# Attention stage walked by pairs of key heads, with the first keys placed by TensorE (eight cores)

## The chip, the cores and the metric

The kernel runs on one Trainium2 chip, on all 8 of its cores. Each core takes four of the 32 batches and no data goes between cores. The metric is the device time of the slowest core in microseconds (us).

## The reference

The program is a chain of four blocks on `x` (32 x 56 x 256). The change touches the first one alone, a cross attention over a context of 1500 tokens:

```python
q = hidden_state @ Wq + bq              # 32 query heads of 8, four of them to each of 8 key heads
k = encoder_hidden_state @ Wk + bk      # (b, 1500, 8 heads, 8)
v = encoder_hidden_state @ Wv + bv
scores = einsum('bkgld,bksd->bkgls', q, k) / sqrt(8) + mask
attn = softmax(scores, axis=-1)
out = einsum('bkgls,bksd->bkgld', attn, v) @ Wo + bo
x = layernorm(out + hidden_state) * gamma + beta
```

After it come a recurrent block over the 56 tokens, a latent attention over the same context with an MLP, and a second recurrent block. They take more than half of the time and are the same in both kernels.

## The kernel before

`layer0` (from line 138) computes the attention for the core's four batches. Everything is arranged by hand, engine by engine, with semaphores.

*The pieces.* Keys and queries are split into three bf16 pieces each, and six products of pieces (K_PIECES, Q_PIECES) stand in the rows of `ks` and `q`: 8 dimensions x 6 slots = 48 rows for one head, two heads one above the other = 96 rows (SROWS). Three more rows (to MROWS = 99) hold the negated maximum of the scores, against ones in `ks`, so that one matmul gives score minus maximum. A tile `ks[:, j]` holds head pair j of four; 448 columns of `q` (PW) hold the 4 x 56 queries of either head.

*How pieces come to their rows.* ScalarE evacuates a 500-token chunk of K and V (`kv_evacuate`, L263), rounds it (`split_first`, L269); VectorE or GpSimd takes the rest (`split_rest`, L279), ScalarE rounds that (`split_second`, L273), and the last piece follows (`split_last`, L283). SyncE then stores the pieces to DRAM with their repetitions (`store_k`, L227) and loads them back with the rows in place (`load_k`, L235). The same is done with the queries (`store_q`, `load_q`).

*The two passes over the scores.* "Rows" (`rows`, L575) are a first pass: 128 queries against 500 keys, of which VectorE takes the maximum (`reduce_rows`, L698); a batch has NR = 14 groups of 128 queries by three chunks, 42 rows in all. A short chain on VectorE (`pieces`, L707 to L716) makes three bf16 pieces of the negated maxima; TensorE transposes them (L624), VectorE copies them (L758) and a DMA from SyncE's queue puts them into `q` (L509), for which `scores` waits (`neg_in`). The second pass (`scores`, L537) has the 128 keys of a step in the partitions and a pair of heads in the columns; ScalarE takes the exponential of two pairs at once (L666), and `values` (L556) multiplies by V in fp32, eight matmuls a step, onto one accumulator of four 32-row groups. V is transposed by TensorE (`turn_v`, L588) and copied by VectorE (L739).

*The order.* One body for each batch b walks twelve steps of 128 tokens (NT). In a step TensorE gives the scores of pairs 0 and 1, one or two rows, the scores of pairs 2 and 3, the values of the step before, and more rows. The list FRONT_UNITS sets which rows and other units (kv chunks, turns, the denominators `den` L612, the output product `out` L617) stand in which step, over three PSUM banks in turn (4, 5, 6). The rows of batch b+1 are done in body b, the first ten of batch b+2 in its last three steps (EARLY_ROWS). Bodies b = -2 and -1 hold rows only. There a filling matmul of 64 fp32 columns stands behind each row (`keep_clock`, L120).

*The front.* `early_pe` does the queries, K and V of batches 0 and 1, and waits for a flag that says whether the mask is all zeros (`flag_done`); then TensorE branches to a program with or without the mask (the data here have zeros). The 42 rows of batch 0 wait for its keys from DRAM.

## Time and profile before

| | us |
|---|---|
| median of three runs | 468.5 (462.41, 468.5, 481.42) |
| the profiled execution, device time | 462.34 |
| its span, slowest core (core 7) | 460.5 |
| spans of the other cores | 452.7 to 459.4 |
| attention block, from the start to its last values | 217.6 |
| TensorE busy in the span | 403.5 |
| VectorE / ScalarE / GpSimd busy | 240.8 / 191.9 / 70.3 |

Of the profiled execution's 462.34 us, 1.8 us lie around the span. Busy TensorE time is modelled from pipelined matmuls. Times in the rows below run from the start of the span.

### The profile page before, as it was taken

How to read it: one execution, taken by the hardware profiler on the slowest of the kernel's cores; microseconds unless marked ns; L12 is line 12 of the kernel's file. 1: busy time of each engine (PE TensorE's matmuls, PEld its weight loads, DVE VectorE, ACT ScalarE, POOL GpSimd, SP SyncE). 2: the span in 40 equal slices, each digit the busy share in tenths (PEclk: the TensorE clock that was granted, in tenths of full speed). 3: DMA queues.
4: the chain of work that ended last, by engine and by line, in shares of the span. 5: the costliest groups of instructions: out<-in, count | busy, mean ns of one | idle time of the engine just before them, and what ended most of it. 6: DMA issues, size and time to landing. Idle time of an engine off the chain costs nothing. (4 is left out here: it accounts for less than half of the span.)

```text
span 460.5 us, 7459 instructions; the slowest of 8 cores (452.7 to 460.5 us)
## 1 busy us (share of the span) xinstructions
PE 403.5 (88%) x2719; PEld 250.0 (54%) x2719; DVE 240.8 (52%) x525; ACT 191.9 (42%) x322; POOL 70.3 (15%) x99
## 2 busy tenths in 40 slices
PE   3959898999999999998789978699999959899873
PEld 2428665433343343333479946445556638699752
DVE  1328587666878778110556924355455410369541
ACT  1542003557646645878034013155545342431121
POOL 9215105002300000000101700200100010105300
PEclk9975596899999999999599979899999999999989
DMA  7958662813612100000299900210100000000000
GB/s 174 320 126 206 172 153 48 267 36 89 168 42 69 36 1 0 3 1 1 73 295 309 307 1 1 84 47 22 49 0 1 1 6 1 0 2 2 0 1 20
DMA packets 23241, 36.09 MB, mean 78 GB/s; under 512 B 6472, under 2 KB 17048, under 8 KB 22808
## 3 DMA queue, kind: packets, MB, share of 16 engines
q1 hardware_dynamic: 23198, 35.54, 27.4%
q8 instruction: 25, 0.41, 0.4%
q14 instruction: 18, 0.15, 0.1%
HBM read 29.91 MB, written 5.57 MB: 77 GB/s over the span
## 5 line engine op out<-in xcount | busy, mean ns | idle before, releaser
L698 DVE TENSOR_REDUCE part_max<-ps_a 128x1 f32<-128x500 f32 x168 | 104.5, 671 | 32.0 <-PE ps_a L575 30.5
L666 ACT ACTIVATE probs<-ps_a 128x896 f32<-128x896 f32 (+1 forms) x96 | 85.1, 916 | 44.0 <-PE ps_a L537 43.0
L575 PE MATMUL ps_a<-ks,q 96*128 96x500 bf16 (+1 forms) x192 | 67.6, 433 | 9.0 <-DMA ks<-k_scr 6.7
L537 PE MATMUL ps_a<-q,ks 99*128 99x448 bf16 (+1 forms) x192 | 52.6, 362 | 1.0 <-ACT probs L666 0.3
L556 PE MATMUL ps_a<-probs,vp 128*32 128x224 f32 (+1 forms) x768 | 46.3, 359 | 0.6 <-ACT probs L666 0.6
L575 PEld LDWEIGHTS ps_a<-ks,q 96*128 96x128 bf16 (+1 forms) x192 | 20.0, 123 | 39.7 <-DVE part_max L698 14.9
L2114 DVE CUSTOM_DVE_ANT_0 f_masked<-ps_c,f_mp 112x432 f32<-112x432 f32 x32 | 18.2, 605 | 29.5 <-PE ps_c L1966 29.5
L556 PEld LDWEIGHTS ps_a<-probs,vp 128*32 128x32 f32 (+1 forms) x768 | 20.0, 109 | 24.1 <-issue 16.3
L257 PE MATMUL ps_a<-ctx_t,wkv 128*128 128x500 f32 x48 | 26.3, 692 | 4.5 <-DMA ctx_t<-in_ctx_t 4.0
L120 PEld LDWEIGHTS ps_a<-wkv 128*128 128x128 f32 x104 | 27.0, 273 | 5.2 <-issue 2.7
L537 PEld LDWEIGHTS ps_a<-q,ks 99*128 99x128 bf16 (+1 forms) x192 | 16.7, 102 | 22.6 <-ACT probs L666 8.1
L120 PE MATMUL ps_a<-wkv 128*128 128x64 f32 x104 | 24.1, 325 | 0.0
L263 ACT ACTIVATE kv_t<-ps_a,bkv 128x500 f32<-128x500 f32 x12 | 7.9, 675 | 38.7 <-PE ps_a L257 38.7
L2088 ACT ACTIVATE f_probs<-f_masked,f_neg_max 112x432 f32<-112x432 f32 x32 | 20.6, 647 | 5.4 <-DVE f_neg_max L2114 5.4
L746 DVE RECIPROCAL den_inv<-ps_a 128x224 f32<-128x224 f32 x4 | 6.2, 1558 | 26.1 <-PE ps_a L612 26.1
L2079 ACT ACTIVATE f_probs_t<-ps_c 108x448 f32<-108x448 f32 x16 | 8.7, 544 | 25.0 <-PE ps_c L1977 24.8
L279 POOL TENSOR_TENSOR k_rest<-kv_t,k_piece 64x1500 f32<-64x1500 f32 x3 | 9.1, 3023 | 63.0 <-ACT k_piece L269 63.0
L257 PEld LDWEIGHTS ps_a<-ctx_t,wkv 128*128 128x128 f32 x48 | 9.9, 222 | 15.8 <-issue 13.1
L1966 PE MATMUL ps_c<-f_kt,f_q_two 32*112 32x432 f32 x64 | 15.7, 565 | 2.4 <-issue 1.6
L765 POOL TENSOR_TENSOR o_n<-o_raw,den_inv 128x224 f32<-128x224 f32 x4 | 2.6, 656 | 95.5 <-DVE den_inv L746 95.5
L1977 PEld LDWEIGHTS ps_c<-ident,f_probs 112*108 112x108 f32 x128 | 12.1, 132 | 9.0 <-issue 8.3
L113 ACT ACT_TABLE_LOAD x11 | 14.1, 1283 | 6.7 <-PEq L2304 5.8
(296 smaller groups left out, 641.0 us busy)
## 6 DMA issues: line engine op xcount, KB each, us to landing
ctx_t<-in_ctx_t SPq DMA_DIRECT2D x3, 1500.0 KB, 11.1
ks<-k_scr SPq DMA_DIRECT2D x24, 187.5 KB, 3.6
kept_mlp_w<-in_mlp_w SPq DMA_DIRECT2D x2, 1024.0 KB, 8.8
k_scr<-k_piece SPq DMA_DIRECT2D x6, 281.2 KB, 4.7
ctx_t<-in_ctx_t SPq DMA_DIRECT2D x3, 500.0 KB, 7.3
mask<-in_mask SPq DMA_DIRECT2D x1, 1500.0 KB, 16.6
k_scr<-k_piece SPq DMA_DIRECT2D x8, 187.5 KB, 5.1
c_context<-in_ctx_t SPq DMA_DIRECT2D x4, 375.0 KB, 3.3
```

The costliest lines, as they stand in the source:

```text
L113: act.activation(warm[:, 1:2], warm[:, 0:1], func).then_inc(done, 1)
L120: pe.matmul(out, held, moving, start=True, stop=True)
L257: mm = pe.matmul(ps[:, bank, 0:SC], wkv[:, k], ctx_t[n % 2][:, k, chunk(c)], start=(k == 0), stop=(k == KC - 1))
L537: mm = pe.matmul(out, ks[par][0:MROWS, 2 * pair + i, at], q[b][0:MROWS, 2 * pair + i], start=True, stop=not with_mask)
L556: mm = pe.matmul(ps[32 * j:32 * j + 32, ACC, 0:QW], lhs, probs[t % 2][0:rows, j // 2, j % 2, h], start=(t == 0 and h == 0), stop=(t == NT ...
L575: mm = pe.matmul(out, q[n][0:SROWS, j, cols], ks[which][0:SROWS, j, chunk(c)], start=True, stop=not with_mask)
L666: act.activation(probs[t % 2][0:n, pair].rearrange("p i h n -> p i (h n)"), ps[0:n, bank:bank + 2, 0:PW], ACT.Exp).then_inc(probs_done, 1)
L698: dve.tensor_reduce(part_max[:, r, c:c + 1], ps[:, bank, 0:SC], AX_X, ALU.max).then_inc(row_read, 1)
L1966: pe.matmul(ps[0:2 * L, ROW[u % 2], 0:TF], q_two[which][own, k].rearrange("p h l -> p (h l)"), kt[which][own, k], start=True, stop=True).t ...
L1977: mm = pe.transpose(ps[0:VT, TURN[k], i * 2 * L:(i + 1) * 2 * L], probs[par][:, 4 * k + i, t * VT:(t + 1) * VT], ident[0:2 * L, 0:2 * L])
L2088: act.activation(probs[1 - par][:, u], masked[:, u % 4], ACT.Exp, scale=-1.0, bias=neg_max[1 - par][:, u:u + 1], accum_out=row_sum[1 - par ...
L2114: dve.tensor_tensor_reduce(out=masked[:, u % 4], in0=ps[0:2 * L, ROW[u % 2], 0:TF], in1=mp[1 - par][:], scale=1.0, scalar=-NEG_BIG, op0=AL ...
```

## The change

A stage is now half a batch: s = 2b + p, where p picks a *pair of key-head pairs* (two tiles of `ks`, NR = 7 groups of 128 queries, 21 rows). There are eight stages of twelve steps. In a step TensorE gives one unit of scores (two matmuls), one or two rows, four value matmuls and then any other unit; before, a step had twice all that. `values` runs over the four 32-row groups of the accumulator once in a step, and two stages of a batch add to the same accumulator. `probs` has four buffers of one unit in place of two of two.

The negated maxima are made, transposed and stored once for each stage (eight times in place of four, each half as large), in step 9, and the DMA is issued by ScalarE (`store_neg`) behind the exponential of that step, where SyncE did it before.

For batch 0, pair p = 0, keys and queries come to their rows without DRAM: TensorE multiplies the pieces by 0/1 matrices (`place_k`, `place_q`, two more loads), and ScalarE and VectorE copy them from PSUM (`key_casts`, `key_copies`). The pieces of chunk 2 are made and placed behind the first rows. The other pair of batch 0 still takes the way through DRAM. Stores are three DMAs in place of six. The mask comes in two halves, one looked at by VectorE, the other by ScalarE, ahead of the last chunk of batch 0's context.

K and V of batch 1 are projected in stage -1 at steps 8, 9 and 10, after the last row of stage 0; ScalarE and GpSimd split them chunk by chunk. K and V of batches 2 and 3 are projected in stages 0/1 and 2/3. Eight rows of the next stage are done in a stage's last four steps. Nine matmuls on a constant tile `dense` stand at TensorE's start, one and five ahead of the placings, and 256 bf16 columns of it behind the rows from the eighth on, in stage -1. The program without the mask now stands first behind the branch. Layouts of the weights follow the new order of heads.

```diff
 PW = 2 * QW
-NR = NJ * PW // P
+NR = 7
+FILL = 256
 ROWS = NR * NKV
-UNITS = NT * NJ // 2
+STAGES = 2 * B
 TURN_TILES = NT // 2
...
+PROBS = 4
+KV_STEPS = ((0, 3), (0, 7), (1, 1))
+FIRST_KV_STEPS = (8, 9, 10)
+MID_STEP = (1, 4)
...
 
 
-EARLY_ROWS = 10
-ROWS_AT = {9: 3, 10: 4, 11: 3, 0: 4, 1: 4, 2: 3, 3: 4, 4: 4, 5: 4, 6: 4, 7: 4, 8: 1}
-OTHERS_AT = {1: [("den", -1, 0)], 2: [("turn", 1, 0), ("turn", 1, 1)], 3: [("kv", 3, 0)], 4: [("out", -1, 0)],
-             5: [("kv", 3, 1)], 8: [("kv", 3, 2)]}
+EARLY_ROWS = 8
+ROWS_AT = (2, 2, 1, 2, 1, 2, 2, 1, 2, 2, 2, 2)
+FIRST_ROWS_AT = (2, 2, 1, 2, 1, 2, 2, 1, 0, 2, 3, 3)
+EARLY_STEP = 8
 NEG_STEP = 9
 
...
+def others_at(s, t):
+
+    b = s // 2
+    if s < -1:
+        return []
+    if s % 2 == 0:
+        kinds = {1: [("den", b - 1, 0)], 5: [("out", b - 1, 0)]}
+    else:
+        kinds = {10 if s == -1 else 2: [("turn", b + 1, 0), ("turn", b + 1, 1)]}
+    if s == -1:
+        chunks = [("kv", 1, FIRST_KV_STEPS.index(t))] if t in FIRST_KV_STEPS else []
+    else:
+        chunks = [("kv", b + 2, KV_STEPS.index((s % 2, t)))] if (s % 2, t) in KV_STEPS else []
+    return chunks + kinds.get(t, [])
...
+            sp.dma_start(place_k[:].rearrange("p r j m -> p (r j m)").bitcast(I32), a["place_k"]).then_inc(place_in, 16)
+            sp.dma_start(place_q[:].rearrange("p r j h m -> p (r j h m)").bitcast(I32), a["place_q"])\
+              .then_inc(place_in, 16)
+            sp.dma_start(ctx_t[0][:, :, chunk(1)], ctx_view[0][:, :, chunk(1)]).then_inc(ctx_first[1], 16)
+            for g in range(PAIRS):
+                sp.dma_start(mask[:, g], a["mask0"][:, g]).then_inc(mask_in[g], 16)
+            sp.dma_start(ctx_t[0][:, :, chunk(2)], ctx_view[0][:, :, chunk(2)]).then_inc(ctx_first[2], 16)
+            sp.dma_start(ident[:], a["ident"]).then_inc(ident_in, 16)
             sp.dma_start(ctx_t[1][:], ctx_view[1]).then_inc(ctx_in, 16)
-            sp.dma_start(mask[:], a["mask0"]).then_inc(mask_in, 16)
-            store_q(sp, 0)
-            sp.wait_ge(split_done, 1)
-            store_k(sp, 0, PARTS_IN[0])
+            sp.dma_start(mask_sel[:], a["mask_sel"]).then_inc(sel_in, 16)
...
+            sp.dma_start(ks[1][SROWS:MROWS].rearrange("p j s -> p (j s)").bitcast(I32), a["ones_b"]).then_inc(ones_in, 16)
+            for b in range(1, B):
+                for p in range(2):
+                    load_q(sp, b, p)
+            sp.wait_ge(kv_mm, NKV)
+            sp.wait_ge(ctx_in, 16)
+            sp.dma_start(ctx_t[0][:], ctx_view[2]).then_inc(ctx_in, 16)
+            sp.wait_ge(split_done, splits(1))
...
+        def place_keys(pe, c):
+
+            pe.wait_ge(split_done, c + 1)
+            if c == 2:
+                pe.wait_ge(k_place_act, 1)
+                pe.wait_ge(k_place_dve, 1)
+            for j in range(2):
+                for r in range(3):
+                    mm = pe.matmul(ps[:, PLACE_BANKS[c][j], 0:SC], place_k[:, r, j], k_piece[:, r, chunk(c)],
+                                   start=(r == 0), stop=(r == 2))
+            mm.then_inc(k_place_mm, 1)
+
...
+            keep_clock(pe, ps[:, ACC, 0:512], dense[:, 0:P], dense[:], 9)
             pe.wait_ge(loaded, 48)
             query_rows(pe, 0)
+            query_rows(pe, 1)
...
-                kv_chunk(pe, 1, c, EARLY_KV[1][c])
+            pe.wait_ge(kv_read, 1)
+            keep_clock(pe, ps[:, FRONT[0], 0:512], dense[:, 0:P], dense[:], 1)
+            place_keys(pe, 0)
+            keep_clock(pe, ps[:, FRONT[0], 0:512], dense[:, 0:P], dense[:], 5)
+            place_keys(pe, 1)
+            kv_chunk(pe, 0, 2, FRONT[0])
+            pe.wait_ge(abs_done, 1)
...
+        def key_copies(dve, c):
+
+            dve.wait_ge(k_place_mm, c + 1)
+            dve.tensor_scalar(ks[0][:, 1, chunk(c)], ps[0:MROWS, PLACE_BANKS[c][1], 0:SC], ones_rows[0:MROWS], None,
+                              ALU.add)\
+               .then_inc(k_place_dve, 1)
...
+        def store_neg(act, m):
+
+            act.wait_ge(negt_done, m + 1)
+            n, p = divmod(m, 2)
+            act.dma_start(q[n][SROWS:MROWS, p], neg_t[:]).then_inc(neg_in, 16)
 
...
-            def values(n, t, which):
-
+            def values(m, t):
+
+                n, half = divmod(m, 2)
                 _, rows = tokens(t)
-                if t == 0:
+                unit = NT * m + t
+                if t == 0 and half == 0:
                     pe.wait_ge(vt_read, 2 * (n + 1))
                     if n > 0:
                         pe.wait_ge(acc_read, n)
-                pe.wait_ge(probs_done, UNITS * n + 2 * (t + 1))
-                for h in range(2):
-                    for j in range(NJ):
-                        lhs = vp[which][0:rows, t].rearrange("p k c -> p (k c)")[:, 64 * j + 16 * h:64 * j + 16 * h + 32]
-                        mm = pe.matmul(ps[32 * j:32 * j + 32, ACC, 0:QW], lhs, probs[t % 2][0:rows, j // 2, j % 2, h],
-                                       start=(t == 0 and h == 0), stop=(t == NT - 1), skip_group_check=True)
...
-                        rows(n, i, n % 2, bank)
-                        if b < 0:
-
-                            keep_clock(pe, ps[:, Q_BANKS[-1], 0:HALF], wkv[:, 0], wkv[:, 0, 0:HALF], 1)
+                        rows(n, i, bank)
+                        if s == -1 and n == 0 and i >= NR:
+                            keep_clock(pe, ps[:, Q_BANKS[-1], 0:FILL], dense[:, 0:P], dense[:, 0:FILL], 1)
+                        if n == 0 and i == NR:
+                            place_keys(pe, 2)
...
-                    if t == KV_STEPS[0] and b >= -1:
-                        act.wait_ge(vt_mm, 2 * (b + 2))
-                        act.wait_ge(split_done, splits(b + 1))
-                    if t in KV_STEPS:
-                        c = KV_STEPS.index(t)
-                        kv_evacuate(act, n, c, kv_t[nx], banks["kv", c])
-                    if t == KV_STEPS[-1]:
+                if t == NEG_STEP and there("neg", s + 1):
+                    store_neg(act, s + 1)
+                if s == -1:
+                    if t in FIRST_KV_STEPS:
+                        c = FIRST_KV_STEPS.index(t)
+                        kv_evacuate(act, 1, c, kv_t[1], banks["kv", 1, c])
+                        act.wait_ge(kv_read, NKV + c + 1)
+                        split_first(act, 1, chunk(c), NKV + c + 1)
+                        if c > 0:
+                            split_second(act, chunk(c - 1), NKV + c)
+                    if t == NT - 1:
+                        split_second(act, chunk(NKV - 1), 2 * NKV)
+                n = b + 2
```

Three places in the order of instructions follow. The first is TensorE around the end of the first maxima, before: the last kv chunk, the transposed maxima (L624), then the rows of batch 1 with their fillers, up to the first scores (L537).

```order
L257 MATMUL ps_a<-ctx_t,wkv 128x500 [waits ctx_in,row_read]
L257 MATMUL ps_a<-ctx_t,wkv 128x500
L624 MATMUL ps_a<-identb,neg_piece 42x128 [waits chain,identb_set,row_read]
L575 MATMUL ps_a<-ks,q 128x500 [waits q_in1,k_in0,row_read]
L120 MATMUL ps_a<-wkv 128x64
L575 MATMUL ps_a<-ks,q 128x500 [waits kv_read]
L120 MATMUL ps_a<-wkv 128x64
L575 MATMUL ps_a<-ks,q 128x500 [waits negt_done]
...
L575 MATMUL ps_a<-ks,q 128x500 [waits row_read]
L120 MATMUL ps_a<-wkv 128x64
L537 MATMUL ps_a<-q,ks 128x448 [waits ones_in,kv_read,k_in2,neg_in]
L537 MATMUL ps_a<-q,ks 128x448
```

And the same place now: L666 are rows, L144 fillers, L290 kv chunks, L717 the transposed maxima, L679 the turn of V, L622 scores.

```order
L666 MATMUL ps_a<-ks,q 128x500 [waits row_read]
L144 MATMUL ps_a<-dense 128x256
L290 MATMUL ps_a<-ctx_t,wkv 128x500 [waits ctx_in,row_read]
L290 MATMUL ps_a<-ctx_t,wkv 128x500
L717 MATMUL ps_a<-identb,neg_piece 21x128 [waits chain,identb_set,row_read]
L666 MATMUL ps_a<-ks,q 128x500 [waits q_in0,k_in1,row_read]
L666 MATMUL ps_a<-ks,q 128x500 [waits kv_read]
L290 MATMUL ps_a<-ctx_t,wkv 128x500 [waits ctx_in,negt_done]
...
L666 MATMUL ps_a<-ks,q 128x500 [waits kv_read]
L290 MATMUL ps_a<-ctx_t,wkv 128x500 [waits ctx_in,row_read]
...
L666 MATMUL ps_a<-ks,q 128x500 [waits vt_read] x2
L622 MATMUL ps_a<-q,ks 128x448 [waits k_place_dve,k_place_act,neg_in]
L622 MATMUL ps_a<-q,ks 128x448
```

The three kv chunks and the turn of V have moved in behind the first maxima, ahead of the first scores. Eight rows stand there in place of ten, without fillers.

The second is one step of TensorE well inside a body, before: rows L575, scores L537, values L556.

```order
L537 MATMUL ps_a<-q,ks 128x448 [waits probs_done]
L537 MATMUL ps_a<-q,ks 128x448
L575 MATMUL ps_a<-ks,q 128x500 [waits row_read] x2
L537 MATMUL ps_a<-q,ks 128x448 [waits probs_done]
L537 MATMUL ps_a<-q,ks 128x448
L556 MATMUL ps_a<-probs,vp 32x224 [waits probs_done]
L556 MATMUL ps_a<-probs,vp 32x224 x7
L575 MATMUL ps_a<-ks,q 128x500 [waits row_read] x2
```

And now, two steps: scores L622, rows L666, values L642.

```order
L622 MATMUL ps_a<-q,ks 128x448 [waits probs_done]
L622 MATMUL ps_a<-q,ks 128x448
L666 MATMUL ps_a<-ks,q 128x500 [waits row_read]
L642 MATMUL ps_a<-probs,vp 32x224 [waits probs_done]
L642 MATMUL ps_a<-probs,vp 32x224 x3
L622 MATMUL ps_a<-q,ks 128x448 [waits probs_done]
L622 MATMUL ps_a<-q,ks 128x448
L666 MATMUL ps_a<-ks,q 128x500 [waits row_read] x2
L642 MATMUL ps_a<-probs,vp 32x224 [waits probs_done]
L642 MATMUL ps_a<-probs,vp 32x224 x3
```

The values stand in two blocks of four in place of one of eight, each behind rows and no longer behind scores.

The third is ScalarE from the first maxima to the fifth exponential, before: kv evacuation L263, first and second piece L269 and L273, exponentials L666.

```order
L263 ACTIVATE kv_t<-ps_a,bkv 128x500 [waits kv_mm] x2
L269 ACTIVATE k_piece<-kv_t 64x1500 [waits k_out,kv_read]
L273 ACTIVATE k_piece<-k_rest 64x1500 [waits rest_done]
L666 ACTIVATE probs<-ps_a 128x896 [waits score_mm] x4
L666 ACTIVATE probs<-ps_a 128x896 [waits score_mm,pv_mm] x4
```

And now: the same three are L296, L302 and L306, the DMA of the maxima L596, exponentials L752.

```order
L302 ACTIVATE k_piece<-kv_t 64x500 [waits k_out,kv_read]
L596 DMA q<-neg_t 3x7x128 [waits negt_done]
L296 ACTIVATE kv_t<-ps_a,bkv 128x500 [waits kv_mm]
L302 ACTIVATE k_piece<-kv_t 64x500 [waits k_out,kv_read]
L306 ACTIVATE k_piece<-k_rest 64x500 [waits rest_done]
L296 ACTIVATE kv_t<-ps_a,bkv 128x500 [waits kv_mm]
L302 ACTIVATE k_piece<-kv_t 64x500 [waits k_out,kv_read]
L306 ACTIVATE k_piece<-k_rest 64x500 [waits rest_done] x2
L752 ACTIVATE probs<-ps_a 128x896 [waits score_mm] x4
L296 ACTIVATE kv_t<-ps_a,bkv 128x500 [waits kv_mm,split_done,vt_mm]
```

Behind the DMA seven operations on batch 1's K and V stand ahead of the first exponential; batch 2's evacuations come between the exponentials.

## Rows read from the trace of the kernel before

**Rows 1.** Windows of core 7: span; busy PE, PEld, DVE, ACT, POOL; clock; DMA.
```profile
31.50:52.00 20.50, 20.02 (x84) 16.32 (x84) 16.69 (x26) 2.91 (x2) 7.55 (x4) 0.50 0.78 211
...
78.70:121.00 42.30, 41.93 (x321) 16.54 (x321) 29.34 (x53) 27.53 (x32) 5.43 (x3) 0.95 0.43 131
121.00:158.00 37.00, 35.58 (x312) 14.15 (x310) 29.71 (x53) 21.85 (x26) 2.21 (x2) 1.00 0.28 62
158.00:193.00 35.00, 33.42 (x303) 13.27 (x299) 22.24 (x41) 21.86 (x27) 0.66 (x1) 1.00 0.04 10
193.00:217.60 24.60, 23.04 (x244) 8.99 (x244) 1.97 (x2) 19.49 (x25) 0.66 (x1) 1.00 0.01 1
217.60:460.50 242.90, 207.74 (x1299) 155.54 (x1299) 114.69 (x298) 79.88 (x193) 33.70 (x74) 0.95 0.19 58
```

**Rows 2.** Timeline of TensorE inside the second body: start, duration, line, tiles, count.
```profile
141.55 0.60 PE L575 MATMUL ps_a<-ks,q 96*128 96x500 bf16 x2
141.98 0.54 PE L537 MATMUL ps_a<-q,ks 99*128 99x448 bf16 x2
142.36 0.74 PE L575 MATMUL ps_a<-ks,q 96*128 96x500 bf16 x3
143.04 0.55 PE L537 MATMUL ps_a<-q,ks 99*128 99x448 bf16 x2
143.52 0.96 PE L556 MATMUL ps_a<-probs,vp 128*32 128x224 f32 x16
144.42 0.38 PE L575 MATMUL ps_a<-ks,q 96*128 96x500 bf16 x1
```

**Rows 3.** Page, costliest groups: busy, mean ns, idle before and its releaser.
```profile
L698 DVE TENSOR_REDUCE part_max<-ps_a 128x1 f32<-128x500 f32 x168 | 104.5, 671 | 32.0 <-PE ps_a L575 30.5
```

**Rows 4.** Windows of core 7 with the granted clock (after POOL).
```profile
26.00:31.50 5.50, 0.00 (x0) 0.03 (x1) 0.02 (x1) 1.85 (x4) 1.45 (x1) 0.73 0.85 209
56.00:58.00 2.00, 2.00 (x14) 1.51 (x12) 1.59 (x3) 0.68 (x1) 0.00 (x0) 1.00 0.74 88
73.00:74.00 1.00, 1.00 (x5) 0.92 (x6) 1.00 (x3) 0.00 (x0) 1.00 (x1) 0.50 0.00 0
```

**Rows 5.** Timeline of TensorE: kv chunks, a pause, and behind the later branch.
```profile
9.64 7.84 PE L257 MATMUL ps_a<-ctx_t,wkv 128*128 128x500 f32 x12 [2.78 <-DMA ctx_t<-in_ctx_t]
...
52.73 3.43 PE L257 MATMUL ps_a<-ctx_t,wkv 128*128 128x500 f32 x4 [1.21 <-DMA ctx_t<-in_ctx_t]
...
67.80 1.94 PE L257 MATMUL ps_a<-ctx_t,wkv 128*128 128x500 f32 x4
...
71.34 0.37 PE L575 MATMUL ps_a<-ks,q 96*128 96x500 bf16 x1 [1.00 <-DMA ks<-k_scr]
...
297.68 1.69 PE L1991 MATMUL ps_c<-c_context,kept_c_kv_w 128*128 128x432 f32 x4 [1.50 <-issue]
```

**Rows 6.** Timelines of ScalarE, VectorE and SyncE's queue in the front.
```profile
13.41 0.68 ACT L263 ACTIVATE kv_t<-ps_a,bkv 128x500 f32<-128x500 f32 x1 [4.98 <-PE ps_a L257]
...
78.80 0.92 ACT L666 ACTIVATE probs<-ps_a 128x896 f32<-128x896 f32 x1 [2.27 <-PE ps_a L537]
...
16.13 0.67 DVE L283 TENSOR_TENSOR k_piece<-k_rest,k_piece 64x500 bf16<-64x500 f32 x1 [0.69 <-ACT k_piece L273]
...
70.63 0.85 SPq L509 DMA_DIRECT2D q<-neg_t  x1
```

**Rows 7.** DMA issues: count, size of one, median us to landing.
```profile
ctx_t<-in_ctx_t SPq DMA_DIRECT2D x3, 1500.0 KB, 11.1
...
k_scr<-k_piece SPq DMA_DIRECT2D x8, 187.5 KB, 5.1
...
q<-q_scr SPq DMA_DIRECT2D x8, 84.0 KB, 3.3
```

**Rows 8.** Waits from 121 to 158 us: total, times, longest.
```profile
PEld ps_a L575 <- DVE part_max L698: 4.6, 13, 0.5
...
PEld ps_a L556 <- issue: 4.1, 11, 0.4
```

More of the change, by code:

```diff
@@ L64, in front_order, with there @@
+def there(kind, n):
+    if kind in ("row", "neg"):
+        return 0 <= n < STAGES
+    return 0 <= n < B
 def front_order():
     units = []
-    late, early = iter(range(EARLY_ROWS, ROWS)), iter(range(EARLY_ROWS))
-    for t in range(NT):
-        off, rows = (2, early) if t >= NEG_STEP else (1, late)
-        mine = [("row", off, next(rows)) for _ in range(ROWS_AT[t])]
-        if t == NEG_STEP:
-            units.append((t, 0, "neg", 1, 0))
-        others = OTHERS_AT.get(t, [])
-        units.append((t, 0) + mine[0])
-        units += [(t, 1) + row for row in mine[1:2]]
-        units += [(t, 2) + unit for unit in others]
-        units += [(t, 2) + row for row in mine[2:]]
@@ L78, in front_order @@
-    return units
+    for s in range(-2, STAGES + 1):
+        late, early = iter(range(EARLY_ROWS, ROWS)), iter(range(EARLY_ROWS))
+        for t in range(NT):
+            m, rows = (s + 2, early) if t >= EARLY_STEP else (s + 1, late)
+            count = (FIRST_ROWS_AT if s == -1 else ROWS_AT)[t]
+            mine = [(s, t, 0, "row", m, next(rows)) for _ in range(count)]
+            if t == NEG_STEP:
+                mine.insert(0 if s == -1 else 1, (s, t, 0, "neg", s + 1, 0))
+            units += mine
+            units += [(s, t, 1) + unit for unit in others_at(s, t)]
@@ L81 @@
+    return [unit for unit in units if there(*unit[3:5])]
 FRONT_UNITS = front_order()
@@ L570, in rows @@
[L570 to L576 removed]
+                            pe.wait_ge(sel_in, 16)
@@ new lines, in rows @@
+                    if u % NR == 0:
+                        pe.wait_ge(k_place_act, c + 1)
+                        pe.wait_ge(k_place_dve, c + 1)
+                elif u == 0:
+                    pe.wait_ge(k_in[half], 32 * (n + half))
+                    pe.wait_ge(q_in[n], 32 if n == 0 else 64)
+                for j in range(i * P // PW, ((i + 1) * P - 1) // PW + 1):
+                    first, last = max(i * P, j * PW), min((i + 1) * P, (j + 1) * PW)
+                    out = ps[first - i * P:last - i * P, bank, 0:SC]
+                    mm = pe.matmul(out, q[n][0:SROWS, half, first:last], ks[n % 2][0:SROWS, 2 * half + j, chunk(c)],
+                                   start=True, stop=not with_mask)
@@ L630, in pe_body @@
                 front(t, 0)
+                if t == 0 and there("row", s - 1):
+                    values(s - 1, NT - 1)
+                if t > 0 and there("row", s):
+                    values(s, t - 1)
                 front(t, 1)
[L632 to L649 removed]
```

537 lines of the change are left out of this document (282 added, 255 removed).

## Prediction

> **What bounds the kernel now.** I read the table by stage first [rows 1]. The attention block ends at 217.6 us and leaves 242.9 us that the change doesn't touch. Inside the block there are three regimes. Up to 78.7 us no exponential is taken: the time goes to the rows and maxima of batch 0 and the first ten rows of batch 1, at a mean granted clock of 0.50 from 31.5 to 52 us. From 78.7 to 193 us three bodies take 42.3, 37.0 and 35.0 us with TensorE busy nearly all of it (41.93, 35.58 and 33.42 us) and ScalarE and VectorE free for a fifth or more. The last body, which has no rows, takes 24.6 us. So behind the first exponential a row costs what it adds on TensorE: (37.0 - 24.6 - 0.9 for the turn of V) / 42 = 0.27 us. The timeline of a step says the same [rows 2]: between 141.55 and 144.42 us four rows take 0.43 + 0.68 = 1.11 us of start-to-start time, 0.28 each. Ahead of the first exponential a row costs more, since VectorE reads it in 0.67 us [rows 3] and nothing else fills TensorE. This is the lever of the change: rows moved from the front into the bodies are cheaper by half or more.
>
> **The first exponential: when do the rows start?** Before, they start at 31.5 us, 5.5 us after TensorE had fallen idle [rows 4], because keys had to come back from DRAM. In the changed kernel they hang on a chain. The first context chunk is there at 9.64 us [rows 5]. A kv chunk takes 3.43 us at 1.2 GHz and 1.94 at 2.4 [rows 5]. Evacuation and three pieces of a 500-token chunk took 13.41 to 16.80 us, so 3.4 us [rows 6]. The placed queries are copied inside the first such chain, which I take as 0.6 us (between 0 and two such copies, 1.3). Chunk 1 repeats the 3.4 us. Placing is six 500-column matmuls, 0.21 us each by the pitch of two rows [rows 2] or twice that at half clock: 1.3 to 2.5. Then come the kv chunk that was put behind (1.9 to 3.4), its evacuation 0.7, the flag 0.2, and the branch, which later in the program left TensorE without work for 1.5 us [rows 5]. At full clock that is 9.6 + 1.9 + 3.4 + 0.6 + 3.4 + 1.3 + 1.9 + 0.7 + 0.2 + 1.5 = 24.5 us, at half 9.6 + 3.4 + 3.4 + 0.6 + 3.4 + 2.5 + 3.4 + 0.7 + 0.2 + 1.5 = 28.7. I take 27.
>
> **From there to the first exponential.** 21 rows in place of 42 at 0.67 us are 14.1 us, and VectorE has three further operations of 0.67 among them (two pieces of chunk 2 and its copy), 16.1 in all. Placing chunk 2 stands in TensorE's queue behind the eighth row and is partly bare, up to 2.5: 16 to 18.5, I take 17.5, so the maxima are complete at 44.5. Behind them stand three kv chunks of batch 1 (3.4 + 1.9 + 1.9, or 5.8 at full clock; the first hides the 1 us chain of the maxima), eight rows at 0.4 = 3.2, the turn 0.9, the transposed maxima 0.2, waits for evacuations and copies 0.7: 10.8 to 12.3, I take 12. With 0.5 for the first scores that is 57.0 us. Adding all lower and all upper ends gives 52 and 60. Before it is 78.8 [rows 6]. Gain in the front: **21.8 us**.
>
> For batch 1's rows the other pair's keys come through DRAM: its pieces are complete at about 33 (27, four reductions and two pieces at 0.67, and ScalarE's two roundings), three stores and two loads at 5.1 and about 4 us [rows 7] land it near 44, and it is asked for at 48 to 49. That is hidden, with 4 us to spare.
>
> **What comes back behind the first exponential.** Batch 2's K and V were projected in the front and now stand in stages 0 and 1: 3 x 1.94 = **+5.8**. 52 rows were ahead of the first exponential, now 29: 23 x 0.28 = **+6.4**. Four more maxima, each with a transposition and a chain: **+1**. ScalarE has the second piece of batch 1's last chunk ahead of its first exponential, and must wait for GpSimd's two subtractions for it: 0 to 3, I take **+1.5**. In the first body the mean clock was 0.95 over 42.3 us [rows 1]. The kv chunks that now stand just ahead of it are what raised the clock to 1.00 by 56 us [rows 4], so **-2.1**.
>
> The step itself: the values stand in two blocks of four matmuls and each block has a switch to fp32 weights. Scores ahead of rows cost 0.38 us, ahead of values 0.48 [rows 2], so one more switch a step costs 0.1; the bare wait of the weight load ahead of values is at most 0.4 (4.1 us over 11) [rows 8]. 48 more switches are +4.8, with 19 as the upper end. Against it: rows bunch four in a step between two value blocks, and TensorE waits 4.6 us a body for VectorE there [rows 8]; now there are two rows in each half step of 1.4 us against 1.2 us of VectorE. Up to 4.6 x 3 = 13.8 can come back, and I take one third of it, 4.6. Net **0**, ends -9 and +14.
>
> The delivery of the maxima: before, it had three steps of 2.75 us to come, now three of 1.4 = 4.2. The transposition and copy are done 1.3 us into step 9. A load of 84 KB from SyncE's queue lands in 3.3 us [rows 7], so it comes 4.6 us after the step's start: 0.4 late, seven times, less where a stage has other units: **+2**. The issue takes 0.85 us [rows 6], now of ScalarE's queue, and the exponential of the next step stands behind it; with 0.92 us for one [rows 6] in steps of 1.4 it has 0.5 us of slack in each, so nothing more is added. The ends are 0 and, with the 5.1 us of a store of k_scr [rows 7], 7 x 2.2 = 15. The Trainium skill, DMA: Bandwidth & Descriptors, section Anatomy of one DMA, says that a fixed part of about 2 us, mostly the receipt of the write, doesn't shrink with size, so that halving the 10.5 KB saves nothing and each of the eight deliveries pays in full. By that figure delivery would come 3.3 us into the 4.2 us (an estimate from that page) and the +2 would be 0. The rows here show only larger transfers.
>
> **Sum.** 462.3 - 21.8 + 5.8 + 6.4 + 1.0 + 1.5 - 2.1 + 0 + 2.0 = **455.1 us**, against the profiled execution's 462.34 (span 460.5 and 1.8 around it). It is 7 us or 1.6% faster. The profiled one is the fastest of the three shown, and their median is 468.5; taken as a median, the changed kernel could read up to 6 us above my number, and the range holds that.
>
> **Rivals.**
> *A: the clock stays at 2.4 GHz through the front.* For it: nine early matmuls, fillers ahead of the placings, and a gap of 2 to 3 us before the rows where it was 5.5. Against it: TensorE waited 1.00 us ahead of 71.34 [rows 5], and at 73 us the clock was at 0.50 [rows 4]. Then the first exponential comes at 52 to 53, 4.5 us sooner, and with the half of the waits I charged (2 us) it is 448.5.
> *B: the feed is late, so that the early start turns into waiting.* SyncE issues twelve loads of queries ahead of batch 2's context. That context would be issued at about 50 and land 11.1 us later [rows 7], at 61; the first kv chunk of stage 0 asks for it at 61 to 62. Batch 1's keys are complete at about 61, stored and loaded by about 74, and asked for at step 8 of stage 0, about 74. If both are late by 3 to 4 us, 455 + 7 = 462: no gain. For it: no slack in either. Against it: SyncE has nothing else to do then.
> *C: slower, by the delivery of the maxima.* If ScalarE's DMA lands in 5.1 us or the steps shrink below 1.4, every stage begins with TensorE waiting 2.2 us: +15 - 2 = 468.5. It decides from a wait of 1.4 us a stage (7 us eaten), and by over 2% only from 3.7 us. For it: seven such places and a margin of zero. Against it: nothing of that size was that slow in rows 7 on a quiet queue.
> *D: the split value blocks cost the full 0.4 us each*, +14: 469. The wait of the weight load was hidden behind running matmuls before, so I give it little.
>
> **How the numbers follow.** The forecast case has 0.46 and its own range is 451 to 459; a third of it lies below 453.1, which is 2% under (about what a measurement of this kernel can tell from no change). A has 0.27, nearly all of it faster by over 2%. B has 0.15 (same). C has 0.08 and D 0.04, of which two thirds lie within 2% and one third beyond. That gives faster 0.43, same 0.49, slower 0.08 with a little on either side for what I don't see. The range, 443 to 469, reaches from A's early end to C and D.
>
> **What would show it.** In the changed profile: the first rows at 24.5 to 28.7 us, the first exponential at 57 (52 to 60), half-batch stages of about 18.5 us (21 where they hold two kv chunks), a last one of 12, the attention block's last values at about 210. Each stage's first scores should wait 0 to 1 us for the DMA of the maxima. The prediction is wrong if the first exponential comes after 62, if the steps take over 1.5 us with rows in them, if TensorE waits for ctx_t or ks over 3 us in stage 0, or if the 243 us behind the block move.

## The result and the profile after

The changed kernel takes 471.6 us (median of four runs, 470.85 to 473.2) against 465.5 (459.5 to 481.4) for the kernel before; the ratio is 1.0236, 95% interval 1.0165 to 1.0307. It leaves out executions in which the cores of one die ran longer at a lower clock, so it isn't the quotient of the medians. The kernel is slower by about 2.4%, where 455.1 was forecast, and outside the range of 443 to 469. The profiled execution took 473.2 us, its span is 471.4 on core 2.

The windows by stage of core 2 answer to [rows 1]. Columns as there.

```profile
31.50:50.90 19.40, 18.33 (x68) 7.07 (x67) 15.47 (x31) 6.14 (x11) 5.05 (x5) 0.83 0.76 158
50.90:76.70 25.80, 20.50 (x145) 6.89 (x144) 14.44 (x28) 11.96 (x15) 2.86 (x3) 0.98 0.77 207
76.70:103.60 26.90, 24.54 (x162) 7.92 (x161) 15.27 (x30) 14.16 (x16) 6.06 (x2) 0.82 0.21 44
103.60:132.50 28.90, 28.90 (x165) 9.60 (x163) 16.20 (x29) 12.47 (x15) 0.66 (x1) 0.78 0.35 91
132.50:155.30 22.80, 20.02 (x163) 7.04 (x161) 15.22 (x31) 14.12 (x15) 6.06 (x2) 1.00 0.25 52
...
175.00:193.30 18.30, 18.12 (x159) 6.28 (x157) 15.23 (x31) 11.04 (x13) 0.00 (x0) 1.00 0.01 3
...
224.70:471.40 246.70, 211.51 (x1299) 157.43 (x1299) 114.72 (x298) 79.94 (x193) 33.36 (x74) 0.92 0.20 57
```

The first exponential is at 50.9 us instead of 78.8. Stages 0 to 7 start at 50.9, 76.7, 103.6, 132.5, 155.3, 175.0, 193.3 and 211.0 us. Stages with the same work differ: 1 and 3 each hold one kv chunk and a turn of V, and take 26.9 and 22.8 us; stage 5, without the chunk, takes 18.3. The clock column tells part of it, 0.82 in stage 1 and 0.78 in stage 2. The attention block ends at 224.7 against 217.6, although it began its exponentials 28 us sooner. The unchanged rest takes 246.7 against 242.9.

TensorE's timeline in the front answers to [rows 5], the granted clock to [rows 4].

```profile
9.89 1.92 PE L290 MATMUL ps_a<-ctx_t,wkv 128*128 128x500 f32 x4 [0.18 <-DMA ctx_t<-in_ctx_t]
...
24.40 0.79 PE L666 MATMUL ps_a<-ks,q 96*128 96x500 bf16 x3 [1.84 <-issue]
...
40.04 1.94 PE L290 MATMUL ps_a<-ctx_t,wkv 128*128 128x500 f32 x4
...
49.73 0.54 PE L622 MATMUL ps_a<-q,ks 99*128 99x448 bf16 x2
```

```profile
24.40:28.00 3.60, 2.08 (x8) 0.97 0.12 44
28.00:38.00 10.00, 9.42 (x27) 0.50 0.65 133
...
40.00:50.00 10.00, 9.22 (x36) 1.00 0.78 146
```

The first two kv chunks run at full clock (1.92 and 1.94 us, not 3.43), the rows start at 24.40 and all 21 have run by 40.0, though ten of these us were at half clock. The three chunks of batch 1 behind them have the full clock again.

A step of a half-batch stage is called a half step from here on. Inside a body ([rows 2]) a half step with two rows has a pitch of 1.42 us, 179.56 to 180.98:

```profile
179.56 0.55 PE L622 MATMUL ps_a<-q,ks 99*128 99x448 bf16 x2
179.95 0.59 PE L666 MATMUL ps_a<-ks,q 96*128 96x500 bf16 x2
180.46 0.59 PE L642 MATMUL ps_a<-probs,vp 128*32 128x224 f32 x8
180.98 0.55 PE L622 MATMUL ps_a<-q,ks 99*128 99x448 bf16 x2
```

Where the time goes is in the waits of TensorE behind the first exponential, and in the timeline at the first of them (in brackets the idle time ahead of the row):

```profile
PE ps_a L622 <- DMA q<-neg_t: 8.5, 3, 4.2
PE ps_a L666 <- issue: 1.0, 1, 1.0
PE ps_a L666 <- DVE part_max L794: 0.9, 5, 0.2
```

```profile
70.90 0.58 PE L642 MATMUL ps_a<-probs,vp 128*32 128x224 f32 x8
75.70 0.93 PE L622 MATMUL ps_a<-q,ks 99*128 99x448 bf16 x2 [4.22 <-DMA q<-neg_t]
76.43 1.04 PE L666 MATMUL ps_a<-ks,q 96*128 96x500 bf16 x2
```

Three waits make up the 8.5 us: 4.22 us ahead of stage 1, 2.14 ahead of stage 2 and 2.10 ahead of stage 4. They are for the DMA that brings the negated maxima into the last rows of the queries. Stages 3, 5, 6 and 7 don't wait. Just ahead of stages 1, 2 and 4, in the last half steps of stages 0, 1 and 3, SyncE's bulk transfers are in flight: batch 3's context and the late loads, issued from 62.3 to 64.3 us; the stores of batch 2's pieces, at 94.8; those of batch 3's, at 146.8. The DMA rows by queue (packets, MB, share of 16 engines) show what this does. ScalarE issues the maxima of stage 1 at 68.48 us, and those of stage 3, where nothing else is in flight, at 128.93. In the next fence q1 is SyncE's queue and q10 ScalarE's; the first line is the stretch 68.5 to 72.6 us, the next two 72.6 to 75.3, the last 130.2 to 130.6.

```profile
q1 hardware_dynamic: 450, 1.47, 103.3%
...
q1 hardware_dynamic: 122, 0.64, 65.1%
...
q10 hardware_dynamic: 24, 0.01, 1.0%
...
q10 hardware_dynamic: 24, 0.01, 6.6%
```

In the first stretch the 16 engines move 450 packets of the bulk, and none of the 24 of the maxima. These move between 72.6 and 75.3 us, until the bulk ends. The 24 for stage 3 move 1.4 us after their issue, within 0.2 us. In the trace's single packets, on all eight cores and ahead of all three stages, the last one of the maxima ended within 1.0 us of the end of the bulk, whenever that was.

On core 2 the first two of these pauses are paid a second time. Its clock behind the first and the second pause, and behind the third:

```profile
75.70:90.00 14.30, 14.30 (x76) 0.65 0.00 1
102.50:117.00 14.50, 14.32 (x55) 0.53 0.68 181
154.70:160.00 5.30, 5.30 (x41) 1.00 0.82 172
```

TensorE is busy all the time. The share of the clock that is lost, times the length of the window, is 14.3 x 0.35 = 5.0 and 14.5 x 0.47 = 6.8 us: 11.8 in all, an estimate of what the clock cost. Behind the third pause nothing was lost on this core. At two levels, 1.0 and 0.5, that is 10 us at half clock behind the first pause and 14 behind the second.

### The profile page after: what moved, and what is told of

Same layout as the page of the kernel before. It is cut to its first block and busy times, and to the rows that moved or that the text cites. A ratio compares the mean times of both kernels' runs of the same rounds, so it can differ in the third digit from the quotient of the medians.

```text
span 471.4 us, 7435 instructions; the slowest of 8 cores (462.0 to 471.4 us)
## 1 busy us (share of the span) xinstructions
PE 416.1 (88%) x2679; PEld 229.4 (49%) x2679; DVE 249.7 (53%) x559; ACT 196.2 (42%) x332; POOL 67.2 (14%) x103
## 5 line engine op out<-in xcount | busy, mean ns | idle before, releaser
L752 ACT ACTIVATE probs<-ps_a 128x896 f32<-128x896 f32 x96 | 87.4, 914 | 58.3 <-PE ps_a L622 57.2
L666 PE MATMUL ps_a<-ks,q 96*128 96x500 bf16 (+1 forms) x192 | 61.6, 413 | 6.4 <-DVE part_max L794 3.0
L622 PE MATMUL ps_a<-q,ks 99*128 99x448 bf16 x192 | 55.7, 373 | 8.5 <-DMA q<-neg_t 8.5
L642 PE MATMUL ps_a<-probs,vp 128*32 128x224 f32 (+1 forms) x768 | 58.6, 378 | 1.4 <-ACT probs L752 0.8
L666 PEld LDWEIGHTS ps_a<-ks,q 96*128 96x128 bf16 (+1 forms) x192 | 17.4, 105 | 35.5 <-DVE part_max L794 12.1
L642 PEld LDWEIGHTS ps_a<-probs,vp 128*32 128x32 f32 (+1 forms) x768 | 15.4, 110 | 38.5 <-issue 27.5
L622 PEld LDWEIGHTS ps_a<-q,ks 99*128 99x128 bf16 x192 | 12.5, 101 | 44.2 <-issue 28.6
L290 PE MATMUL ps_a<-ctx_t,wkv 128*128 128x500 f32 x48 | 26.3, 676 | 0.3 <-DMA ctx_t<-in_ctx_t 0.2
L296 ACT ACTIVATE kv_t<-ps_a,bkv 128x500 f32<-128x500 f32 x12 | 8.1, 675 | 29.4 <-PE ps_a L290 29.4
L312 POOL TENSOR_TENSOR k_rest<-kv_t,k_piece 64x500 f32<-64x500 f32 (+1 forms) x5 | 9.4, 1887 | 68.1 <-ACT k_piece L302 68.1
L2077 PE MATMUL ps_c<-ident,f_probs 112*108 112x112 f32 x128 | 15.8, 265 | 0.5 <-ACT f_probs L2188 0.5
L2101 PE MATMUL ps_c<-kept_c_kv_w,c_context 128*108 128x256 f32 x64 | 15.3, 382 | 0.0
L1566 POOL TENSOR_TENSOR b_rs<-b_rt,b_state 128x224 f32<-128x224 f32 x16 | 10.5, 658 | 28.9 <-DVE b_state L1440 28.5
```

What stands on the lines that cost most here:

```text
L290: mm = pe.matmul(ps[:, bank, 0:SC], wkv[:, k], ctx_t[n % 2][:, k, chunk(c)], start=(k == 0), stop=(k == KC - 1))
L622: mm = pe.matmul(out, ks[par][:, 2 * p + j, at], q[b][:, p, j * PW:(j + 1) * PW], start=True, stop=not with_mask)
L642: mm = pe.matmul(ps[32 * c:32 * c + 32, ACC, 0:QW], lhs, probs[unit % PROBS][0:rows, j, h], start=(t == 0 and half == 0), stop=(t == NT - ...
L666: mm = pe.matmul(out, q[n][0:SROWS, half, first:last], ks[n % 2][0:SROWS, 2 * half + j, chunk(c)], start=True, stop=not with_mask)
L752: act.activation(probs[unit % PROBS][0:n].rearrange("p h j n -> p h (j n)"), ps[0:n, bank:bank + 2, 0:PW], ACT.Exp).then_inc(probs_done, 1)
L2077: mm = pe.transpose(ps[0:VT, TURN[k], i * 2 * L:(i + 1) * 2 * L], probs[par][:, 4 * k + i, t * VT:(t + 1) * VT], ident[0:2 * L, 0:2 * L])
```

## The experiments

All ratios are to the kernel before, measured on the same chip. "Body" below is the time from a core's first exponential to its last copy of the outputs (before 137.3 us, changed 170.0, means over the eight cores of the profiled execution). Line numbers shift by a few in the variants.

**Hold the bulk back.** Two waits are added on SyncE's queue, none taken away.

```diff
+            sp.wait_ge(neg_in, 32)
             for dst, src in ((bo, a["bo"]), (x_nat, a["x_nat"]), (wo, a["wo"]), (den_sel, a["den_sel"])):
...
                 sp.wait_ge(k_in[1], 32 * (b + 1))
+                sp.wait_ge(neg_in, 16 * (s + 2))
                 store_k(sp, b % 2)
```

> SyncE holds its bulk transfers back until the negated maxima of the next stage have landed: batch 3's context with the late loads (in stage 0), and the stores of batch 2's and batch 3's K pieces (in stages 1 and 3). Theory 1 (the maxima's DMA is late because the bulk transfers of SyncE occupy the same DMA engines when it is issued): the three waits of TensorE for q<-neg_t, 8.5 us in the changed kernel, fall below 1.5 us in all, the half clock after each of them (about 10 us lost) goes too, and the block ends about 15 us sooner: 453 to 459 us. Rival 2 (ScalarE's queue or the completion of its DMA is slow by itself): the waits stay at 8.5 us and the time at 471. Rival 3 (the two value blocks a step cost the time): waits may go, but the time falls by no more than the 8.5 us, to 463, with no change of the clock.

Measured: 454.6 us, ratio 0.9858 (0.979 to 0.9926). No core waits for q<-neg_t any more but core 7, 0.8 us once. Stages 0 and 1 of core 2:

```profile
51.50:73.20 21.70, 20.11 (x146) 1.00 0.57 131
73.20:93.90 20.70, 20.02 (x163) 1.00 0.43 122
```

They take 21.7 and 20.7 us, against 25.8 and 26.9, at full clock. The body is 155.0 us; core 4, whose clock fell at 67 us, has 158.5, and the others 153.8 to 155.0. Two more waits on the queue that nobody needed in a hurry turn a kernel that is 2.4% slower into one that is 1.4% faster.

**Wait or clock?** The pauses are kept, and filled with dense matmuls.

```diff
+PAUSE_FILL = {1: 17, 2: 8, 4: 8}
...
                 if t == 0:
+                    if s in PAUSE_FILL:
+                        pe.wait_ge(probs_done, unit - 1)
+                        keep_clock(pe, ps[:, 2 * (unit % 2), 0:512], dense[:, 0:P], dense[:], PAUSE_FILL[s])
                     pe.wait_ge(neg_in, 16 * (s + 1))
```

> The waits stay, but TensorE spends them on 17, 8 and 8 dense matmuls of 512 columns (3.6, 1.7 and 1.7 us at full clock) ahead of the first scores of stages 1, 2 and 4. If the half clock after the pauses is a loss of its own (theory 1's second part), the granted clock stays at 1.00 behind the first two pauses and the block ends some 8 to 10 us sooner: 462 to 465 us, with 8.5 us of wait and filler still there. If the clock falls for another reason (the load of all cores together), the granted clock falls at the same places or elsewhere and the time is 471 or more.

Measured: 463.7 us, ratio 1.0049 (1.0013 to 1.0085). The timeline ahead of stage 1, and the window of stage 0:

```profile
72.12 3.84 PE L145 MATMUL ps_a<-dense 128*128 128x512 bf16 x17
76.64 0.55 PE L626 MATMUL ps_a<-q,ks 99*128 99x448 bf16 x2 [0.68 <-DMA q<-neg_t]
```

```profile
51.00:77.30 26.30, 23.99 (x163) 1.00 0.73 191
```

The maxima still come at 76.6 us, but the clock stays at 1.00 on all cores. The body is 162.1 us: 7.1 more than with the bulk held back, which is the waits alone, and 7.9 less than in the changed kernel, which is the clock. So half of the damage on the mean core was clock; on the slowest it was more by the estimate above, 11.8 us against 8.5.

**Queue or engines?** The maxima are issued from SyncE's queue.

```diff
                 store_k(sp, b % 2)
+                store_neg(sp, s + 1)
                 sp.wait_ge(k_out, STORED * (b + 3))
...
-                if t == NEG_STEP and there("neg", s + 1):
-                    store_neg(act, s + 1)
+                if t == NEG_STEP and s == -1:
+                    store_neg(act, 0)
```

> The seven DMAs of the negated maxima behind the first are issued from SyncE's queue in place of ScalarE's. Theory 1 (bulk traffic on the shared DMA engines): stages 1, 2 and 4 still wait, 2 to 5 us each, since the bulk is ahead of it on the same engines; stages 3, 5, 6 and 7 don't wait: about 471 us. Rival 2 (ScalarE's queue): no wait over 1 us in any stage, and about 455 to 460 us.

Measured: 471.7 us, one run. Waits of core 7:

```profile
PE ps_a L626 <- DMA q<-neg_t: 8.3, 3, 4.5
```

The same waits at the same three places; on core 0 the first is only 0.3 us, as it came to its first exponential 1.6 us later than the others. In this variant the maxima stand behind the bulk in one and the same queue, so it shows that moving them helps nothing. That ScalarE's queue isn't slow by itself is shown by the first experiment, where ScalarE still issues them and the waits are gone.

**Which transfer does it?** The two added lines of the first experiment, one at a time: first the wait ahead of the late loads and the context, then the one ahead of the stores.

> Of the two holds of x1_hold_bulk only the first: batch 3's context and the late loads wait in SyncE's queue for the maxima of stage 1; the stores of K's pieces go out at once. Theory 1: the wait of 4.2 us ahead of stage 1 goes, those of 2.1 us ahead of stages 2 and 4 stay, and with half of the lost clock back the time is 461 to 465 us. If instead the two kinds of traffic only matter together, all three waits go or all stay.

> Only the second hold: the stores of batch 2's and 3's K pieces wait for the maxima of stages 2 and 4; batch 3's context goes out as in the changed kernel. Theory 1: the wait ahead of stage 1 stays at 3.8 to 4.5 us, the other two go, and the time is 460 to 466 us.

Measured: 472.2 us with the context held, 461.5 with the stores held, one run each. The waits were as expected: in the first, core 0 waits 3.4 us in two places; in the second, seven cores wait 3.6 to 4.6 us in one, core 6 4.5.

```profile
PE ps_a L623 <- DMA q<-neg_t: 3.4, 2, 1.8
PE ps_a L667 <- issue: 2.1, 1, 2.1
```

```profile
PE ps_a L623 <- DMA q<-neg_t: 4.5, 1, 4.5
```

So each transfer makes its own wait. But the time of the first missed: seven cores have spans of 452.5 to 460.5 us, core 0 has 470.4. Its clock was at 0.50 from 70 to 80 us with no wait for the maxima there. What stands ahead is another pause, 2.1 us put down to issue, at 66 us: the rows of batch 1, whose keys come back from DRAM (rival B of the prediction). In the changed kernel that wait is 0.7 to 1.6 us over the cores.

**One half step more for the maxima.**

```diff
-ROWS_AT = (2, 2, 1, 2, 1, 2, 2, 1, 2, 2, 2, 2)
-EARLY_STEP = 8
-NEG_STEP = 9
+ROWS_AT = (2, 2, 2, 2, 1, 2, 2, 1, 2, 2, 2, 1)
+EARLY_STEP = 7
+NEG_STEP = 8
```

The table of stage -1, FIRST_ROWS_AT, gets the same row counts up to half step 6, and its maxima stay in half step 9.

> The maxima of each stage but the first are complete one half step earlier, and their transposition and DMA stand at half step 8 in place of 9: 1.4 us more for the delivery. Theory 1: the waits of 4.2, 2.1 and 2.1 us fall by 1.4 each, to 2.8, 0.7 and 0.7, the clock stays up behind the last two, and the time falls by 4 to 9 us: 462 to 468. Rival 3 (value blocks): waits fall as well, but no more than 4 us come back.

Measured: 466.5 us, ratio 1.0108 (1.0038 to 1.0178). The time is as expected, the way to it is not: the waits for the maxima went down to 0.7 us or less in all, and the earlier rows of batch 1 ran into their keys, 2.9 to 4.0 us over the cores. On core 6:

```profile
PE ps_a L666 <- issue: 4.0, 1, 4.0
...
PE ps_a L622 <- DMA q<-neg_t: 0.5, 2, 0.3
```

**The queries behind the keys.** SyncE loads batch 2's and 3's queries behind batch 1's keys; in the changed kernel alone, and on top of the paired values (below).

```diff
-            for b in range(1, B):
-                for p in range(2):
-                    load_q(sp, b, p)
+            for p in range(2):
+                load_q(sp, 1, p)
...
                 load_k(sp, 1, p)
+            for b in range(2, B):
+                for p in range(2):
+                    load_q(sp, b, p)
```

> The changed kernel with only the queries of batches 2 and 3 loaded behind batch 1's keys. Batch 1's keys are in time (wait of 0.7 to 1.6 us at 66 us gone); the key loads and, behind the eight query loads, the context of batch 3 go out at about the same time as before (64 us) or up to 2 us later. Theory 1: the three waits for the maxima stay, the first at 3.5 to 5.5 us, and the time is 466 to 472. Rival B of the prediction (the feed of keys decides): the time falls below 460.

Measured: 470.6 us, one run, as theory 1 has it. The waits of core 1:

```profile
PE ps_a L624 <- DMA q<-neg_t: 9.1, 3, 6.0
PE ps_a L668 <- issue: 1.3, 1, 1.3
```

The context now goes out about 4 us later (on core 4 at 68.0 us, not 64.0), where at most 2 us had been expected; the bulk ends at 76.4 to 78.7 us in place of 74.5 to 75.7, and the first wait grows from 3.8 to 4.5 us to 5.2 to 6.1 over the cores. The wait for the keys hardly moved (0.2 to 1.3 us), which the expectation had wrong.

**Four matmuls of values or eight.** On top of the two holds.

```diff
-                if t > 0 and there("row", s):
-                    values(s, t - 1)
+                if t > 0 and t % 2 == 0 and there("row", s):
+                    values(s, t - 2)
+                    values(s, t - 1)
```

> x1_hold_bulk, and the values of two half steps stand together again, eight matmuls behind every second half step instead of four behind each: 48 blocks fewer, and as many switches between bf16 and fp32 weights. Rival 3 (the split value blocks cost the time), sized by the blocks' pitch of 0.52 us for four against 0.90 for eight: 0.14 us a pair, 48 times, 6.7 us, so 448 us. The prediction's price, 0.1 us a switch, gives 4.8 us: 450. If VectorE's maxima or ScalarE's exponentials then pace the half steps, it is the same as x1_hold_bulk: 454 to 456.

Measured: 452.9 us, ratio 0.9829 (0.9753 to 0.9905). Stages 5 and 6 of core 5, first with pairs, then in the kernel with the holds alone:

```profile
151.70:169.00 17.30, 16.94 (x158) 1.00 0.01 3
169.00:186.20 17.20, 16.95 (x152) 1.00 0.01 1
```

```profile
155.40:173.60 18.20, 18.02 (x159) 1.00 0.01 3
173.60:191.30 17.70, 17.62 (x150) 1.00 0.00 1
```

0.9 and 0.5 us a stage. Over its body this core gains 5.1 us (153.8 to 148.7), 0.11 us for each of 48 blocks, although it now waits 2.1 us for batch 1's keys where it waited 0.3. The two medians are 1.7 us apart, on different chips and with intervals that overlap, so in the time the gain isn't clear of noise. The slowest cores had little of it: cores 0 and 4 lost clock, with bodies of 153.1 and 152.3. Core 4 did so right behind its pause of 2.5 us for batch 1's keys. Core 0 had that pause too and kept the clock for 19 us behind it; it lost it at 85.8 us, behind another pause:

```profile
85.39 0.63 PE L644 MATMUL ps_a<-probs,vp 128*32 128x224 f32 x8 [1.72 <-ACT probs L756]
```

Here TensorE waited for an exponential, and ScalarE had waited 1.95 us for GpSimd's part of batch 2's pieces ahead of it.

With the queries behind the keys on top of the pairs (the diff above):

> x7_paired_values, and SyncE issues the eight loads of batches 2 and 3's queries behind batch 1's key loads in place of ahead of batch 2's context, which so goes out about 3.8 us sooner, and with it batch 1's key stores and loads find the DMA engines free. If batch 1's keys, which come 0.3 to 2.5 us late at about 66 us (the wait put down to issue), are what drops the clock of some cores there (core 0 in x5_hold_context, core 4 in x1_hold_bulk and x7_paired_values), then no core waits over 0.3 us there, all eight have the full clock from 50 to 200 us, and the slowest core ends near the others: 446 to 449 us. If the dip of those cores has another cause, it shows in one or two cores again and the time stays at 452 to 453.

Measured: 453.9 us, ratio 0.9789 (0.974 to 0.9838): neither the time nor its reason came in. The keys are no sooner (they land at 64.5 to 66.7 us as before), TensorE waits 1.9 to 3.4 us for them, and six cores lose clock behind that wait. Their chain is three stores, 8.0 us, and the loads, 5.4, from 53.3 us on, and the context was not in it.

**The keys a half step later.** Rows of batch 1 and the kv chunk of stage 0 change places.

```diff
-KV_STEPS = ((0, 3), (0, 7), (1, 1))
+KV_STEPS = ((0, 3), (0, 8), (1, 1))
...
-            count = (FIRST_ROWS_AT if s == -1 else ROWS_AT)[t]
+            count = (FIRST_ROWS_AT if s in (-1, 0) else ROWS_AT)[t]
```

> x9_queries_behind, and in stage 0 the first rows of batch 1 stand one half step later: none in half step 8, two, three and three in 9 to 11, and the second kv chunk of each even stage in half step 8 in place of 7. Batch 1's keys land at 64.5 to 66.7 us in every kernel so far, 13.4 us behind the store's issue, whatever the context does (8.0 us for the stores, 5.4 for the loads); the rows then ask for them at about 66 us in place of 63 to 64. If the wait of 1.9 to 3.4 us there is what drops the clock of six cores behind it, it falls below 0.7 us and the clock stays full: the slowest core ends 2 to 4 us sooner, 449 to 451 us. If the dip comes without the wait, it stays, and so does the time, 452 to 454.

> The same shift on x1_hold_bulk, with four matmuls of values in each half step: the wait for batch 1's keys (0.3 to 2.0 us over the cores) goes, no core dips behind 64 us (core 4 did), and the block ends within 1 us on all cores at 204 to 206: 451 to 454 us. If the dip of single cores has another cause, one or two of them end 4 us later as before: 454 to 456.

Measured: 449.3 us, ratio 0.9765 (0.9702 to 0.9829), and 451.8 (one run) without the pairs. Core 4 at this place, first in the kernel with the queries behind the keys, then with the shift:

```profile
62.00:66.70 4.70, 2.15 (x7) 1.00 0.86 193
66.70:70.00 3.30, 3.26 (x22) 0.64 0.90 179
70.00:74.00 4.00, 4.00 (x24) 0.50 0.01 3
```

```profile
62.00:66.70 4.70, 3.98 (x20) 1.00 1.01 211
66.70:70.00 3.30, 3.30 (x28) 1.00 0.44 88
70.00:74.00 4.00, 3.80 (x27) 1.00 0.94 276
```

Without the pause the clock holds on all sixteen cores of the two runs, and the bodies lie within 1 us of each other (148.5 to 149.5, and 153.7 to 153.9). Both expectations came in. The mean bodies are 5.0 us apart, 0.10 us for each of the 48 blocks, now without dips of the clock in either. The first of the two has the lowest ratio of all: 2.4% faster than the kernel before, with the change's whole front and its half-batch stages in it.

**The fillers of the front.** The fifteen dense matmuls ahead of the queries and the placings are left out (they compute nothing that is used), on top of the two holds.

```diff
-            keep_clock(pe, ps[:, ACC, 0:512], dense[:, 0:P], dense[:], 9)
...
-            keep_clock(pe, ps[:, FRONT[0], 0:512], dense[:, 0:P], dense[:], 1)
...
-            keep_clock(pe, ps[:, FRONT[0], 0:512], dense[:, 0:P], dense[:], 5)
```

> x1_hold_bulk without the fifteen dense matmuls ahead of the queries and of the two placings of keys. If these fillers, and not the shorter front itself, gave the full clock of the first kv chunks, the chunks take 3.4 us each, the first rows come 3 to 5 us later, at 27.5 to 29.5 us in place of 24.4, and the first exponential at 53 to 56 in place of 51. If the fillers do nothing, both stay within 1 us.

Measured: 459.2 us, one run. On core 2:

```profile
10.11 1.91 PE L290 MATMUL ps_a<-ctx_t,wkv 128*128 128x500 f32 x4 [0.33 <-DMA ctx_t<-in_ctx_t]
...
21.91 3.50 PE L290 MATMUL ps_a<-ctx_t,wkv 128*128 128x500 f32 x4
...
27.41 0.79 PE L665 MATMUL ps_a<-ks,q 96*128 96x500 bf16 x3 [1.84 <-issue]
```

First rows at 27.4, first exponential at 53.5 to 55.7 us over the cores. But the first chunk still takes 1.91 us; only the third ran at half clock. The fillers are worth about 3 us, which the second placing (2.68 us, with them 1.44) and the third chunk (3.50, with them 1.94) make up; they are not what brought the first chunks to full clock.

## Why the prediction was wrong

The sum gave 455.1, the profiled execution 473.2: 18.1 us over. Along the critical core that is the front 6.1 us better than forecast (27.9 gained, not 21.8), the body 20.4 worse (from 138.8 to 173.8 us, +35.0 where the terms gave +14.6), and the rest 3.8 worse.

- **First rows, 24.5 to 28.7, taken as 27.** They came at 24.4, at the end for full clock. Every chunk of that chain was at 1.9 us.
- **First exponential, 57 (52 to 60).** It came at 50.9 (50.5 to 51.6 over the cores), below the lower end. The rows took 15.6 us, not 17.5, though mostly at half clock. The stretch behind them took 10.9, not 12.5, since all three kv chunks were at full clock: rival A's mechanism, but for the ten us of half clock in the rows. Of the 1.5 for ScalarE's last piece at most 0.6 showed: the first scores had run by 50.3.
- **Kv of batch 2, 23 rows, four maxima: +13.2.** With bulk and keys out of the way (the shift on the holds) the body is 153.8 us, against 137.1 on the seven cores that had the full clock before: +16.7. The -2.1 for the clock holds only for the core that had been short of it. So these terms and the step together were 3.5 us short; with the 1.5 for ScalarE, which the sum had placed in the body too, it is 2.0.
- **The step, net 0.** A switch was taken at 0.1 us; a block less gave 0.11, 5.1 in all where 4.8 was taken. Whether the 4.6 us that I took back from TensorE's waits for VectorE came back is not shown. The weight loads of the rows wait 8.8 us for VectorE in the shift on the holds (core 5) where they waited 12.7 (core 7 before), but the waits of weight loads for the exponentials are 13.9 us where they were 10.2. Such waits overlap TensorE's running matmuls, no run measured them alone, and where the 3.5 us lie stays open.
- **The delivery of the maxima: +2. This is the step that failed.** The 3.3 us of a load on a quiet queue was taken as its price at all seven places. At four it was right, or even too much. At three it met bulk traffic, and the waits were 8.5 us. The upper end of 15 us was rightly kept, but its rival C was drawn as a slow landing at every stage, and given 0.08.
- **What none of the cases had: the clock behind a pause.** 11.8 us on the critical core by the estimate above, 7.9 on the mean by the filled pauses. I had used the pause ahead of 71.34 us in the kernel before only as an argument on the front; the same row, followed by 0.50 at 73 us, was a warning for every pause that the change could make. With +8.5 and +11.8 in place of +2 the sum would have been 473.4. What is left is -6.1 in the front, +2.1 in the body and +3.8 in the rest; that these nearly cancel is luck.
- **Rival B, the feed.** The context was in time; batch 1's keys were late by 0.7 to 1.6 us, not 3 to 4. I had the pieces at 61 us and the keys at 74, asked for at 74; they came at 53 and 66, with the same 13 us between and the same missing slack. It costs little in the changed kernel and became the bound as soon as the maxima were on time.
- **Rival D** fell: the price of the split is 0.10 to 0.11 us a block, not 0.4.
- **The rest "doesn't move".** It takes 245.2 us on the mean of the cores against 243.0, at clocks of 0.92 to 0.95 against 0.93 to 0.96. In the twelve kernels above the mean is 243.1 to 246.1 with the same code. What sets this was not tried and stays open.

The Trainium skill, DMA: Bandwidth & Descriptors, section Anatomy of one DMA, gives a fixed part of about 2 us, by which I had made the +2 a 0 (an estimate). The section describes the path of a DMA that GpSimd issues; these were issued by ScalarE. In the quiet stages the trace is in line with the figure: no wait, and the packets move within 1.6 us of the issue. The same page's section Queues, rings and completion order says that SyncE's and ScalarE's queues run on the same 16 engines and that an engine takes turns between its queues packet by packet. The first half is what theory 1 rests on, and moving the maxima to the other queue changed nothing. For the second half the trace shows less sharing than I would read from it: 450 bulk packets passed before the first of the 24. But a packet of that section is a bundle of typically 9 to 17 descriptors, and no run here shows whether the trace counts the same unit, so this doesn't contradict it.

What stays open: how the engines come to serve the bulk first. The runs show that the small transfer ends with the bulk; none separates the order at an engine from a store or a load that blocks it.
